# Column sums of Wq from eight TensorE products of its split pieces, and an earlier copy

**Profile.** The page is one execution under the profiler, slowest core; times in us unless marked ns, Lnnn a source line. Parts: engine busy times, 40 slices in busy tenths (PEclk is TensorE's granted clock), DMA queues, the critical chain, the costliest instruction groups (busy, mean ns, idle before and its releaser), DMA issues.

```text
span 173.8 us, 2530 instructions; the slowest of 8 cores (172.3 to 173.8 us)
## 1 busy us (share of the span) xinstructions
PE 158.2 (91%) x736; PEld 121.9 (70%) x736; DVE 126.9 (73%) x248; ACT 86.2 (50%) x198; POOL 112.8 (65%) x141
## 2 busy tenths in 40 slices
PE   7799889999979964999999999999989999999890
PEld 7477668888668743788888889877684889674240
DVE  0369969999999999349898936163378653799963
ACT  5353495577454673335317457134215465777440
POOL 1018899999999999467755866055584255176760
PEclk9999899999999998799999999999999999999999
DMA  5990787888984898700001000230000000000303
GB/s 152 228 321 24 161 300 197 253 232 205 204 216 130 220 253 290 263 0 0 4 2 2 0 0 0 25 39 0 0 0 0 4 0 0 0 2 2 121 4 121
DMA packets 11335, 17.26 MB, mean 99 GB/s; under 512 B 2793, under 2 KB 3433, under 8 KB 11322
## 3 DMA queue, kind: packets, MB, share of 16 engines
q1 hardware_dynamic: 11322, 17.10, 36.5%
HBM read 16.05 MB, written 1.05 MB: 98 GB/s over the span
## 4 chain that ended last, share of the span: by engine, by line
PE 55%; DVE 20%; DMA 8%; issue 6%; POOL 3%; ACT 3%; SPq 3%; DVEq 0%; POOLq 0%; ACTq 0%
PE bank L1236 42%; DMA rope_s<-in_rope 5%; DMA xin<-in_x 3%; DVE wql L823 2%; DVE bank L838 2%; PE bank L1384 2%; DVE bn L906 2%; PE bank L1320 2%; PE bank L1393 2%; DVE R L915 2%; DVE bank L926 1%; DVE kT L846 1%; PE bank L1481 1%; PE bank L1404 1%; DVE xc L1087 1%
## 5 line engine op out<-in xcount | busy, mean ns | idle before, releaser
L1236 PE MATMUL bank<-wkh,R 128*128 128x512 f32 x152 | 51.4, 401 | 1.9 <-DVE kT L846 1.3
L1236 PE MATMUL bank<-R 128*128 128x512 f32 x192 | 48.1, 398 | 0.8 <-POOL R L398 0.8
L1236 PEld LDWEIGHTS bank<-R 128*128 128x128 f32 x192 | 36.1, 189 | 9.5 <-issue 1.7
L1236 PEld LDWEIGHTS bank<-wkh,R 128*128 128x128 f32 x152 | 28.7, 189 | 9.2 <-issue 1.9
L1236 PE MATMUL bank<-wkl,R 128*128 128x512 f32 x76 | 29.7, 391 | 0.0
L838 DVE SCALAR_TENSOR_TENSOR bank<-wsum,st,bank 128x512 f32<-128x512 f32 x20 | 15.0, 749 | 12.8 <-PE bank L1236 12.8
L398 POOL TENSOR_TENSOR R<-xn,R 128x512 fp32r<-128x512 f32 x16 | 21.2, 1325 | 4.4 <-ACT R L532 4.4
L390 POOL TENSOR_TENSOR R<-xt,R 128x512 fp32r<-128x512 f32 x14 | 18.5, 1323 | 5.8 <-ACT R L532 5.8
L381 POOL TENSOR_TENSOR kr<-kT 128x256 f32<-128x256 f32 x16 | 12.9, 807 | 10.1 <-DVE kT L846 10.1
L367 POOL TENSOR_TENSOR st<-st,consts 128x1 f32<-128x1 f32 x24 | 17.0, 710 | 1.9 <-ACT st L552 1.1
L1236 PEld LDWEIGHTS bank<-wkl,R 128*128 128x128 f32 x76 | 14.3, 189 | 3.0 <-issue 0.2
(11 more groups left out here) (150 smaller groups left out, 272.6 us busy)
## 6 DMA issues: line engine op xcount, KB each, us to landing
xt<-in_x_T SPq DMA_DIRECT2D x16, 256.0 KB, 5.4
xin<-in_x SPq DMA_DIRECT2D x12, 256.0 KB, 4.5
stage_k<-in_wk SPq DMA_DIRECT2D x4, 256.0 KB, 6.1
stage_q<-in_wq SPq DMA_DIRECT2D x4, 256.0 KB, 5.0
stage_k<-in_wa_T SPq DMA_DIRECT2D x4, 256.0 KB, 5.1
x_own<-in_x SPq DMA_DIRECT2D x4, 256.0 KB, 4.5
wv_s<-in_wv SPq DMA_DIRECT2D x4, 256.0 KB, 6.0
stage_q<-in_rhs_T SPq DMA_DIRECT2D x4, 256.0 KB, 4.4
```

The lines of the kernel that those rows point to most:

```text
L1236: last = pe.matmul(ps, a(c), m(c), start=opens and c == 0 and k == 0, stop=closes and c == n - 1 and k == 2)
```

**Timings so far.**

| What | us |
|---|---|
| time, median of 3 runs (lowest, highest) | 177.78 (176.29, 189.39) |
| time of the profiled execution | 175.55 |
| its span on the slowest core (all cores: 172.3 to 173.8) | 173.8 |
| busy: PE / DVE / ACT / POOL | 158.2 / 126.9 / 86.2 / 112.8 |
| three VectorE additions for the sums (44.5, 49.7, 54.6 us) | 1.22, 0.68, 1.14 |
| TensorE product with ones (59.9 us) | 1.02 |
| ScalarE copy to `wsum` (67.1 us) | 0.57 |

**Computes.**

```python
x = x + _L0_attn_ref(_layernorm(x), Wq, Wk, Wv, Wo)      # linear attention, 16 heads
x = x + _L0_xattn_ref(ctx_1024, _layernorm(x), W_a, W_p, V_p)
x = x + _L0_ffn_ref(_layernorm(x), rhs)                  # int8 product

# in _L0_attn_ref, with x already normalised:
q, k, v = x @ Wq, x @ Wk, x @ Wv
q, k = relu(rope(q)), relu(rope(k))
vk = einsum('bhke,bhkd->bhed', v_pad, k)
num = einsum('bhed,bhld->bhle', vk, q)
out = (num[..., :-1] / (num[..., -1:] + 1e-6)) @ Wo
```

**Patch.** The three VectorE additions, their semaphore and the wait for it ahead of the `rhs` loads go. TensorE multiplies ones by the four chunks of `wqh` and of `wql` instead, eight matmuls that gather in the same bank, and does so in step 7 instead of step 9. ScalarE copies the result in step 9, behind the high part of x of tile 8 and ahead of the rounding of that tile's keys, instead of in step 10. `wq_part` stays as a scratch tile under the name `junk_s`.

```diff
@@ SyncE
                     sp.wait_ge(s["wq_lo"], DC)
-                    sp.wait_ge(s["wq_part"], 3)
@@ ScalarE's loop
                 x_hi(i - 1)
+                if i == OWN - 1:
+                    column_sum("wq", 1)
                 k_hi(i - 1)
                 if tile(i + 2):
                     first_guard(i + 2)
                 if RING <= i + 1 < T:
                     first_bias(i + 1)
-                if i == OWN:
-                    column_sum("wq", 1)
@@ VectorE
-            def wq_chunk_sums(n):
...
-                    dve.tensor_tensor(wq_part[:, n, :], wq_s[:, 2 * n, :], wq_s[:, 2 * n + 1, :], ALU.add)\
...
-                    dve.tensor_tensor(wq_part[:, 0, :], wq_part[:, 0, :], wq_part[:, 1, :], ALU.add)\
...
-                if WQ_STEP + DC - 1 <= i < WQ_STEP + DC + 2:
-                    wq_chunk_sums(i - WQ_STEP - DC + 1)
@@ TensorE
             def wq_sums():
 
-                pe.wait_ge(s["wq_part"], 3)
+                pe.wait_ge(s["wq_hi"], DC)
+                pe.wait_ge(s["wq_lo"], DC)
                 pe.wait_ge(s["kmul"], THREE_BANKS - 2)
-                pe.matmul(psX[:, :], ones[:, :], wq_part[:, 0, :], start=True, stop=True).then_inc(s["wq_sum"], 1)
+                for c in range(DC):
+                    pe.matmul(psX[:, :], ones_r[:, :], wqh[:, c, :], start=c == 0, stop=False)
+                    last = pe.matmul(psX[:, :], ones_r[:, :], wql[:, c, :], start=False, stop=c == DC - 1)
+                last.then_inc(s["wq_sum"], 1)
@@ TensorE's loop
-                if i == OWN - 1:
+                if i == OWN - 3:
                     wq_sums()
```

More of the change, by code:

```diff
@@ L112, in decoder_kernel @@
         wsum = sb("wsum", [P, 2, D], F32)
-        wq_part = sb("wq_part", [P, 2, D], F32)
+        junk_s = sb("junk_s", [P, 2, D], F32)
         consts = sb("consts", [P, 4], F32)
@@ L150, in decoder_kernel @@
         att = sb("att", [P, NQ, CW], F32)
-        junk = [wq_part[:, 0, t * P:t * P + PH] for t in range(NQ)]
-        junk_m = [wq_part[:, 1, t * P:t * P + CW] for t in range(NQ)]
+        junk = [junk_s[:, 0, t * P:t * P + PH] for t in range(NQ)]
+        junk_m = [junk_s[:, 1, t * P:t * P + CW] for t in range(NQ)]
         b = [psum(f"bank{i}") for i in range(8)]
@@ L175, in decoder_kernel @@
             bn1_done stats1 neg1 eps1 rstd1 norm1_set normed1
-            ones_set wk_sum wq_part wq_sum wsum_set kc_set qc_set
+            ones_set wk_sum wq_sum wsum_set kc_set qc_set
             xTh_set xTl_first xTl_set K_done Q_done Y_done
@@ L872, in weight_lo @@
                 split_lo(lo[:, c, :], src[:, c, :], hi[:, c, :], f"{name}_lo")
-            def wq_chunk_sums(n):
[L876 to L879, removed]
-                    dve.tensor_tensor(wq_part[:, n, :], wq_s[:, 2 * n, :], wq_s[:, 2 * n + 1, :], ALU.add)\
-                        .then_inc(s["wq_part"], 1)
-                else:
-                    dve.wait_ge(s["wq_part"], 2)
-                    dve.tensor_tensor(wq_part[:, 0, :], wq_part[:, 0, :], wq_part[:, 1, :], ALU.add)\
-                        .then_inc(s["wq_part"], 1)
             def rhs_maximum(n):
```

**Estimate beforehand.** TensorE was taken to set the pace; 0.4 us for the sums, 4.07 us for the wait and 1.7 us for the clock made about 6.2 us. From 177.78 us, less some tenths of gain for VectorE: 171.8 us, range 169.6 to 173.8.

**After the run.** The kernel now needs 3.6% less time.

| | before | after |
|---|---|---|
| time, median (lowest, highest), us | 177.04 (176.29, 189.39) | 169.89 (169.27, 170.56) |
| time of the profiled execution, us | 175.55 | 169.27 |
| its span on the slowest core (on core 7), us | 173.8 (173.8) | 167.5 (167.3) |

The ratio of the times is 0.9639, with a 95% interval of 0.9600 to 0.9679: faster by 3.6%. The ratio leaves out the disturbed run of before at 189.39 us, which the table's median holds.

The account below looks back on a forecast made before the run.

Parts of the forecast that it names:

- the first query product waited for the copy: TensorE, own tiles: largest wait, 4.07 us, until ScalarE's copy of Wq's column sums, behind the rounding of keys, ends at 67.67 us.
- The wait: TensorE before the first query product: moving the copy one step earlier was to gain 4.07 us.
- the slow query products: Twelve query products on TensorE behind the wait: starts spread over 4.44 us instead of 2.77 us, 1.7 us to gain.
- the fallen clock: TensorE's granted clock of 0.62 in the query products: 1.7 us to gain if it stays up without the idle stretch.
- The part that was reckoned at 0.4 us: Sums on TensorE: eight products cost 1.85 us, 1.28 us fall into the gap, the old product's 1.02 us leave.
- the deduction for VectorE: Some tenths of a us off the gain, as VectorE's first query rotation must keep up with the second query product.
- The strongest way to the other side: TensorE waits for key and query rotations instead, clock falls there; about 0.4 us gain, 177.2 us; within 2% given 0.08.
- the base: The kernel's time before the change from which the forecast was reckoned: 177.78 us.

**Why the prediction was right, and the term it mis-sized.**

The main cause of the gain is the move of one ScalarE copy, that of Wq's column sums, one step earlier, out of the step whose waits for GpSimd held it up. With that copy moved alone, and the three VectorE additions and the old product with ones kept, the kernel took 169.82 us, against 169.89 us with the whole change (before: 176.35 us in the same comparison, 177.04 us in that of the change). With everything changed but the copy, it took 175.29 us. With the copy one step early, but behind the rounding of that step's keys, it took 169.71 us: the step counts, and the place within it has slack. Times within a run are those of core 7, the slowest before the change, where no other core is named.

- That the first query product waited for the copy, and the copy for ScalarE's order, was right. The product with ones took its 1.02 us from 59.88 us, so the sums were there near 60.9 us; ScalarE copied them at 67.10 us, though it stood idle for 0.53 us and 0.94 us in between, each time for GpSimd. The Trainium skill's page "TensorE: Matmul & The Clock Gate", section "Architectural detail: the array is 16× 32×32, not 1× 128×128", calls ScalarE and VectorE strict first-in, first-out; this trace agrees, with the copy held for 6.2 us behind instructions that it did not need.
- The wait was put at 4.07 us of gain and the slow query products behind it at 1.7 us. On core 7 the first query product came 67.72 - 63.00 = 4.72 us earlier. Of this, 0.5 us is TensorE's earlier readiness, and 4.2 us are the wait, counted from when the next matmul could have started (the 4.07 us count from the end of the last matmul's record). The twelve matmuls of that product then took 2.74 us instead of 4.44 us, 1.7 us less. Together that is 6.42 us, where 6.2 us were reckoned, and the span of that core fell by 6.5 us. The sum was read from one core, and the terms differ on others: before the change the wait was 2.18 to 4.35 us and the twelve matmuls took 4.08 to 5.29 us. The shortest waits are those of cores 0 to 3, whose TensorE had run at a granted clock of 0.81 from 42 to 54 us.
- That the fallen clock was the price of idling was shown by itself: with twelve extra matmuls put into the wait of the kernel before, and the copy as late as ever, the clock in the query products stayed at 1.00 instead of 0.62, they took 2.86 us, and the kernel 174.72 us against 176.35 us. With only the copy left late, two cores showed a clock of 0.50 and of 1.00 behind waits of the same length, at 0.44 us and 0.24 us a matmul. The Trainium skill's page "TensorE: Matmul & The Clock Gate", section "What's actually happening", ties TensorE's clock to how busy the engine has been, with 1.2 and 2.4 GHz as its levels; this trace agrees, as the 0.50 and the 1.00 are these two levels. The 0.81 of cores 0 to 3 before the change is neither of them, and no run here shows its cause.
- The part that was reckoned at 0.4 us (eight products in an idle gap of 1.28 us, the old product gone) is seen on core 7: the key product behind the eight started 0.44 us later, the one behind the old product's place started 0.11 us earlier and was not stretched by it, and TensorE was ready for the query product 0.5 us sooner. In the time it is not seen: with the old product and the additions kept the kernel was as fast. In the spans a part of it is: the mean of all cores and runs was 167.37 us with the copy moved alone and 167.05 us with the whole change. The gap itself stood on cores 4, 6 and 7 only, with 0.45 to 1.28 us; the others had no such wait.
- The term that was wrong is the deduction for VectorE, said to have to keep up with the second query product. It was to cost some tenths (0.2 us between the sum and the forecast) and cost nothing: after the change TensorE showed no wait for a rotation between 40 and 97 us on any core, and VectorE ended the first query's rotation near 70.4 us, 0.9 us before the second query product at 71.28 us. The step itself is not idle, though: with the copy moved alone, and the three additions still on VectorE, the second query product waited 0.74 to 0.80 us for that rotation on three of the eight cores. The rest of the change took this wait away; whether the additions that left or the earlier sums did it was not measured.
- The strongest way to the other side, that TensorE would wait for rotations instead and lose the clock there, did not come for the same reason: no rotation was late, and the clock stayed at 1.00 in the first query product on all eight cores. Its price holds a slip: 177.78 less 0.4 is 177.4 us, not 177.2 us.
- The forecast of 171.8 us lies 1.9 us above the measured 169.89 us, which is only 0.3 us inside the range. Most of that is the base and not the mechanism: the ratio of 0.9639 on the base of 177.78 us that was used gives 171.4 us. The other 0.4 us are the needless deduction and a sum that came out 0.2 us short of core 7's 6.42 us. The base stood higher than the kernel's usual time: the median of 19 later runs of it is 176.35 us.

**What to carry to other kernels.**

When an engine waits for a small result that was ready long ago, look at what stands ahead of the copy in the copying engine's own order; a move of one instruction past a wait of another chain can be worth more than a saving in the sums themselves (here 3.8% against half a per cent). Count the matmuls behind an idle stretch of TensorE too: here 1.7 us of 6.4 us came back because the clock never fell. Before work is shifted between engines to shorten a chain, move the copy alone: here that was all of the gain in time. Eight products in place of three additions brought the mean core some 0.3 us on top, and the slowest core, which sets the time, nothing.

**What was not expected of the hardware.**

With the eight products kept and only the copy put back late, all eight cores waited 3.08 to 3.15 us for it, and yet the price of the wait differed. On four cores the twelve query products ran at a granted clock of 0.50 and took 5.28 us, on three they took 4.19 to 4.45 us, and on one they ran at 1.00 and took 2.86 us. The spans of core 7 (5.28 us) and core 2 (2.86 us) were 172.5 and 170.0 us. In the kernel before, waits of 2.18 us on core 3 and 4.04 us on core 4 had one price: both took 4.44 us. The waits of 1.25 to 1.69 us that were left when TensorE was kept at work with twelve extra matmuls cost no clock in the query products of any core. So waits of one length can have different prices in one execution, and cores that do the same work then end some 2 us apart.
